# A mixture layer with its routing spread over the shared expert, and causal attention with one exponential for two heads

### What is the reference?

```python
sim = jnp.einsum('bhid,bhjd->bhij', q, k) * scale + bias          # causal attention
attn = jax.nn.softmax(jnp.where(causal_mask, mask_value, sim), axis=-1)
out = jnp.einsum('bhij,bhjd->bhid', attn, v)
...
logits = jnp.einsum('bsd,ed->bse', hidden_states, gate_w)         # mixture: 16 experts, cap 32
scores = jax.nn.softmax(logits, axis=-1).transpose(0, 2, 1)
topk_w, topk_idx = jax.lax.top_k(scores, cap)                     # each expert takes its 32 tokens
...
shared = jnp.einsum('bsf,df->bsd', gelu(gs) * us, Ws_d)           # gs, us: tokens @ Ws_g, Ws_u
return out + shared
```

### What does the change do?

In the mixture layers two blocks become one. Statistics are taken for two batches at a time, ScalarE makes the norm, and transposes, high and low parts and logits of all batches come first, the logits in one PSUM bank. Then the shared expert runs batch by batch, and VectorE does one slot of the routing ahead of each batch. In the causal attention GpSimd subtracts the shift for heads 0 and 1 in place, one exponential on ScalarE takes both heads, and the copy of head 1's transposes goes from VectorE to ScalarE. VectorE adds the projected output to the tokens earlier in its unit. The core of the diff, without the removed lines of the old mixture functions:

```diff
+        def below(b, g):
+            unit = GROUPS * b + g
+            pool.wait_ge(s["mx"], GH * unit + 2)
+            for cols, t in ((slice(0, 128), 0), (slice(128, CAUSAL), 1)):
+                two = prob[g % 2][:, 0:2, cols]
+                last = nc.gpsimd.tensor_tensor(two, two, shift[:, GH * (g % 2):GH * (g % 2) + 2, t:t + 1].broadcast_to(
+                    [128, 2, cols.stop - cols.start]), ALU.subtract)
+            last.then_inc(s["less"], 1)
...
+        def iteration(b, par):
+            for g in range(GROUPS):
+                below(b, g)
+                if g == 2 and not (isinstance(b, int) and b + 1 >= NB):
+                    lanes_of_q(b + 1, 1 - par)
+                if g == 3 and not (isinstance(b, int) and b + 2 >= NB):
+                    prep_n(b + 2)
...
-                    need(pe, s["ptv"], 2 * unit - 2)
-                    pe.wait_ge(s["ex"], GH * (unit - 1) + 2)
+                    need(pe, s["pta"], 3 * unit - 3)
+                    need(pe, s["ptv"], unit - 1)
+                    pe.wait_ge(s["ex01"], unit)
...
+        def exps_of_two(b, g):
+            act.wait_ge(s["less"], GROUPS * b + g + 1)
+            two = prob[g % 2][:, 0:2, :]
+            nc.scalar.activation(two, two, ACT.Exp, scale=-1.0).then_inc(s["ex01"], 1)
...
-                if attend:
-                    exps(b, g, 0)
...
+                n = behind(b, par, g, 1)
+                if n is not None:
+                    copy_p(n[0], n[2], 1, "tr1")
                 if attend:
-                    exps(b, g, 1)
                     exps(b, g, 2)
-                if (n := behind(b, par, g, 1)) is not None:
+                if n is not None:
                     copy_p(n[0], n[2], 3, "tr3")
                     copy_p(n[0], n[2], 2, "trh")
                 if attend:
+                    exps_of_two(b, g)
                     exps(b, g, 3)
...
+                if g == 3 and not first(b):
+                    dve.wait_ge(s["wo"], b)
+                    dve.wait_ge(s["xb"], b)
+                    tiles = bass.ds(2 * (b - 1), 2)
+                    nc.vector.tensor_tensor(x[:, tiles, :], x[:, tiles, :], K[2][:, 0:N].rearrange("p (t d) -> p t d", t=NH),
+                                            ALU.add).then_inc(s["x_done"], 1)
...
-                if g == 3 and not first(b):
-                    dve.wait_ge(s["wo"], b)
-                    dve.wait_ge(s["xb"], b)
-                    tiles = bass.ds(2 * (b - 1), 2)
-                    nc.vector.tensor_tensor(x[:, tiles, :], x[:, tiles, :], K[2][:, 0:N].rearrange("p (t d) -> p t d", t=NH),
-                                            ALU.add).then_inc(s["x_done"], 1)
                 if attend:
                     add_bias(b, g, 3)
                 if n is not None:
-                    copy_p(n[0], n[2], 1, "tr1")
                     copy_p(n[0], n[2], 0, "tr")
...
+        def norm(b):
+            act.wait_ge(s["rstd"], b // TWO + 1)
+            for t in range(NH * b, NH * b + NH):
+                last = nc.scalar.activation(xn_all[:, t, :], x[:, t, :], ACT.Identity, bias=offset[:, 1, t:t + 1],
+                                            scale=rstd[:, 1, t:t + 1])
+            last.then_inc(s["xn"], 1)
+        def high(b):
+            act.wait_ge(s["xt"], b + 1)
+            nc.scalar.copy(xt_hi[:, b, :], Y[b % 2][:, 0:N]).then_inc(s["xth"], 1)
+        act.wait_ge(s["w_loaded"], 48)
+        nc.scalar.copy(w_hi[:, :], w_in[:, :]).then_inc(s["split"], 1)
+        norm(0)
+        for b in range(NB):
+            if b + 1 < NB:
+                norm(b + 1)
+            high(b)
+        for b in range(NB):
+            act.wait_ge(s["gg"], b + 1)
+            need(act, s["hid"], b - 1)
+            nc.scalar.activation(act_g[b % 2][:, :, :], G[b % 2][:, :].rearrange("p (t s) -> p t s", t=FT),
+                                 ACT.Gelu).then_inc(s["gel"], 1)
+            if b == EXP_SLOT:
+                act.wait_ge(s["low"], 1)
+                nc.scalar.activation(low[:, :, :], low[:, :, :], ACT.Exp).then_inc(s["exped"], 1)
...
+        def softmax(step):
+            if step == 0:
+                dve.wait_ge(s["lg"], NB)
+                link(nc.vector.tensor_reduce(top[:, :], logits, AX.X, ALU.max))
+            if step == 1:
+                linked()
...
+        def routing(slot):
+            if slot < 5:
+                softmax(slot)
+            elif (slot - 5) % 3 == 0:
+                greatest((slot - 5) // 3)
+            elif (slot - 5) // 3 < ROUNDS:
+                find((slot - 5) // 3, (slot - 5) % 3 - 1)
+        stats(0)
+        stats(1)
+        dve.wait_ge(s["split"], 1)
+        nc.vector.tensor_tensor(w_lo[:, :], w_in[:, :], w_hi[:, :].bitcast(F32), ALU.subtract).then_inc(s["split"], 1)
+        for p in range(PAIRS):
+            if p + 2 < PAIRS:
+                stats(p + 2)
+            low_x(TWO * p)
+            low_x(TWO * p + 1)
+        for b in range(NB):
+            routing(b)
+            hidden(b)
+            if b > 0:
+                add(b - 1)
+        routing(NB)
+        linked()
+        nc.vector.tensor_copy(token[:, :, :], pos[:, :, :]).then_inc(s["placed"], 1)
+        add(NB - 1)
...
+        turn(0)
+        pe.wait_ge(s["split"], 2)
+        for b in range(NB):
+            if b + 1 < NB:
+                turn(b + 1)
+            logit(b)
+        pe.wait_ge(s["d_loaded"], 48)
+        for b in range(NB):
+            need(pe, s["hid"], b - 1)
+            up(b, G[b % 2], 0, "gg")
+            up(b, U[b % 2], F, "uu")
+            if b == W_SLOT:
+                pe.wait_ge(s["weighed"], 1)
+                for g in range(NG):
+                    for half in range(NH):
+                        tiles = weight[:, half, BG * g:BG * (g + 1), :].rearrange("p b e -> p (b e)")
+                        last = nc.tensor.transpose(W[:, N * g + 128 * half:N * g + 128 * half + 128], tiles, ident[:, :])
+                last.then_inc(s["turned"], 1)
+            if b > 0:
+                down(b - 1)
+        down(NB - 1)
         pe.wait_ge(s["placed"], 1)
```

More of the change, by code:

```diff
@@ L114, in causal_attention @@
     v_pad = [sb(f"v_pad{u}", [128, NH, H, LANE]) for u in range(2)]
-    prob = [sb(f"prob{n}", [128, CAUSAL]) for n in range(2 * GH)]
+    prob = [sb(f"prob{n}", [128, GH, CAUSAL]) for n in range(2)]
     shift = sb("shift", [128, 2 * GH, 2])
@@ L234, in _ @@
         deviations(slice(2 * NH, NT), NB, 3)
-        lanes_of_q(1, 1)
-        prep_n(2)
+        def iteration(b, par):
[5 more added lines that the diff above has]
+                    prep_n(b + 2)
+        iteration(0, 0)
         with pool.Fori(0, (NB - 4) // 2) as i:
             for u in range(2):
[L239 to L243, removed]
+                iteration(2 * i + 1 + u, (1 + u) % 2)
+        for b in range(NB - 3, NB):
+            iteration(b, b % 2)
     @blk.tensor
@@ L287, in attend_v @@
             unit = GROUPS * b + g
-            pe.wait_ge(s["pta"], 2 * unit + 2)
-            pe.wait_ge(s["ptv"], 2 * unit + 2)
+            pe.wait_ge(s["pta"], 3 * unit + 3)
+            pe.wait_ge(s["ptv"], unit + 1)
             if g == 0:
@@ L341, in iteration @@
                 elif n is not None and not first(b):
-                    pe.wait_ge(s["pta"], 2 * unit - 2)
+                    pe.wait_ge(s["pta"], 3 * unit - 3)
                 if g == 0 and prep:
@@ L359, in iteration @@
                 if n is not None:
-                    pe.wait_ge(s["ex"], GH * unit)
+                    pe.wait_ge(s["ex"], 2 * unit)
                     transpose_p(n[0], n[2], 3).then_inc(s["tr3"], 1)
@@ L418, in copy_p @@
             need(act, s["ot"], unit - 1)
-            nc.scalar.copy(prob_t[g % 2][1][:, i % 2, :], K[i][:, 0:CAUSAL]).then_inc(s["pta"], 1)
+            nc.scalar.copy(prob_t[g % 2][i // 2][:, i % 2, :], K[i][:, 0:CAUSAL]).then_inc(s["pta"], 1)
         high_x(0)
@@ L605, in expert_choice_ffn @@
         with ExitStack() as sub:
[L606 to L609, removed]
+            share_and_route(nc, tag + "s_", sub, x, ident, gate_w, ws_g, ws_u, ws_d, tokens, token, owner, batch, xn_all,
+                            entry, of_expert, of_batch, iota, place, E, F, FT, CAP, BG, NG, BQ, NQ)
         with ExitStack() as mid:
@@ L621, in expert_choice_ffn, with share_and_route @@
                 combine(nc, tag + "c_", sub, x, iota, entry, eo_all, E, CAP, BQ, NQ)
-def normalise_and_share(nc, tag, ctx, x, ident, gate_w, ws_g, ws_u, ws_d, tokens, token, logits, xn_all, iota, place,
-                        E, F, FT):
+def share_and_route(nc, tag, ctx, x, ident, gate_w, ws_g, ws_u, ws_d, tokens, token_of, owner, batch, xn_all,
+                    entry, of_expert, of_batch, iota, place, E, F, FT, CAP, BG, NG, BQ, NQ):
     sb = lambda name, shape, dt=F32: ctx.enter_context(nc.sbuf_tensor(tag + name, shape, dt))
@@ L629, in normalise_and_share @@
     C = 2 * F + E
+    TWO, TILES = 2, 2 * NH
+    PAIRS = NB // TWO
+    ROUNDS = CAP // 8
```

(198 more changed lines are left out.)

79 lines of the change are left out of this document (7 added, 72 removed).

### Where does the old version spend its time?

The page is one execution under the profiler, slowest core; times in us unless marked ns, Lnnn a source line. Parts: engine busy times, 40 slices in busy tenths (PEclk is TensorE's granted clock), DMA queues, the critical chain, the costliest instruction groups (busy, mean ns, idle before and its releaser), DMA issues. The chain is left out here.

```text
span 1388.4 us, 38564 instructions
## 1 busy us (share of the span) xinstructions
PE 1231.9 (89%) x13002; PEld 994.3 (72%) x13002; DVE 989.8 (71%) x3163; ACT 773.5 (56%) x2274; POOL 632.6 (46%) x713
## 2 busy tenths in 40 slices
PE   2999888996958998699999999999999997949996
PEld 1666666664954888578887888787887876936886
DVE  4888888887767448587777777777777764766456
ACT  1888888885325330566666666666666662316320
POOL 4222211211315220587777777777777763305210
PEclk9999999998978999899999999999999998969998
DMA  5000000000001210200000000000000000001302
GB/s 135 6 1 0 0 0 0 0 0 17 1 0 39 88 57 4 78 2 2 1 0 1 0 1 0 1 0 1 0 0 0 0 1 17 0 24 42 91 28 63
DMA packets 31650, 24.50 MB, mean 18 GB/s; under 512 B 3803, under 2 KB 29948, under 8 KB 31548
## 3 DMA queue, kind: packets, MB, share of 16 engines
q1 hardware_dynamic: 29020, 20.16, 5.0%
q10 hardware_dynamic: 2528, 3.15, 0.9%
HBM read 21.00 MB, written 2.29 MB: 17 GB/s over the span
## 5 line engine op out<-in xcount | busy, mean ns | idle before, releaser
L1424 ACT ACTIVATE b_prob<-b_S,b_shift 128x256 f32<-128x256 f32 x512 | 236.9, 481 | 197.7 <-DVE b_shift L1490 197.7
L1227 POOL TENSOR_TENSOR b_prob<-b_prob,b_r_sum 128x512 f32<-128x512 f32 x256 | 260.7, 1039 | 129.1 <-DVE b_r_sum L1497 128.7
L1490 DVE TENSOR_REDUCE b_shift<-b_S 128x2 f32<-128x512 f32 x256 | 158.9, 682 | 63.0 <-PE b_S L1304 62.9
L1313 PE MATMUL b_K<-identity,b_prob 128*128 128x128 f32 x1024 | 134.1, 277 | 8.2 <-DVE b_o_t L1509 3.4
L300 PE MATMUL a_K<-identity,a_prob 128*128 128x128 f32 x768 | 118.2, 279 | 14.8 <-DVE tokens L557 9.4
L223 POOL TENSOR_TENSOR a_q_lane<-a_qk,a_lane 128x1024 f32<-128x1024 f32 x16 | 30.3, 1893 | 217.1 <-ACT a_qk L393 217.1
L1313 PEld LDWEIGHTS b_K<-identity,b_prob 128*128 128x128 f32 x1024 | 111.6, 141 | 23.0 <-issue 14.5
L412 ACT ACTIVATE a_prob<-a_prob,a_shift 128x256 f32<-128x256 f32 x256 | 127.8, 499 | 0.0
L1328 PE MATMUL b_K<-b_prob_t,b_v 128*64 128x256 f32 x1024 | 124.6, 385 | 1.8 <-DVE b_prob_t L1502 1.8
L411 ACT ACTIVATE a_prob<-a_prob,a_shift 128x128 f32<-128x128 f32 x256 | 103.3, 403 | 38.7 <-DVE a_shift L488 27.2
L1424 ACT ACTIVATION_READ_ACCUMULATOR b_prob<-b_S,b_shift 128x1 f32 x512 | 108.5, 212 | 0.0
(11 more groups left out here) (220 smaller groups left out, 3227.6 us busy)
## 6 DMA issues: line engine op xcount, KB each, us to landing
f_w_w_in<-wg SPq DMA_DIRECT2D x32, 128.0 KB, 2.2
f_w_w_in<-wu SPq DMA_DIRECT2D x32, 128.0 KB, 2.1
f_w_w_down<-wd SPq DMA_DIRECT2D x32, 128.0 KB, 2.1
out<-tokens SPq DMA_DIRECT2D x1, 2048.0 KB, 8.7
a_bias<-a_bias_by_distance SPq DMA_DIRECT2D x32, 32.0 KB
a_bias<-a_bias_by_distance ACTq DMA_DIRECT2D x32, 32.0 KB
b_w_in<-b_wqk SPq DMA_DIRECT2D x1, 768.0 KB, 5.1
b_w_in<-b_wv SPq DMA_DIRECT2D x1, 512.0 KB
```

The lines of the kernel that those rows point to most:

```text
L1227: nc.gpsimd.tensor_tensor(prob[at][:, :, :], prob[at][:, :, :], r, ALU.mult).then_inc(s["scaled"], 1)
L1313: last = nc.tensor.transpose(K[i][:, N * kt + 128 * t:N * kt + 128 * t + 128], prob[at][:, t, 128 * kt:128 * kt + 128], ident[:, :])
L1424: last = nc.scalar.activation(prob[at][:, t, :], S[i][:, N * t:N * t + N], ACT.Exp, bias=shift[:, at, t:t + 1], accum_out=total[:, at, t:t ...
L1490: nc.vector.tensor_reduce(shift[:, at, :], S[i][:, :].rearrange("p (t k) -> p t k", t=NH), AX.X, ALU.max, negate=True).then_inc(s["mx"], 1)
```

### How long did it take before?

| | us |
|---|---|
| median of three runs | 1392.87 |
| the profiled execution, its span | 1390.2, 1388.4 |
| PE, VectorE (DVE), ScalarE (ACT), GpSimd (POOL) busy in the span | 1231.9, 989.8, 773.5, 632.6 |
| window 200 to 300 us, in the causal attention: PE, DVE, ACT, POOL busy | 89.6, 88.4, 84.1, 18.8 |
| window 360 to 380 us, norm and shared expert: PE, DVE, ACT, POOL busy of 20 us | 20.0, 15.7, 7.3, 8.0 |
| window 400 to 420 us, routing: PE, DVE, ACT, POOL busy of 20 us | 3.2, 15.7, 1.9, 0.7 |

### Faster or slower?

New time over old: 0.9761, so faster.

The changed kernel takes 1362.52 us, median of four runs (1359.19 to 1368.66), against 1393.42 us; the ratio is 0.9761 with a 95% interval of 0.9724 to 0.9798, some 31 us less. The profiled execution is the longest of the four, 1368.66 us with a span of 1366.9 us.

The account below looks back on a forecast made before the run. It took VectorE to hold the mixture's first phase and TensorE the shared expert; some 19 us from two mixtures and 5 us from attention gave 1392.9 - 24, or 1369 us, between 1350 and 1384 us.

Parts of the forecast that it names:

- 5 us for the attention: Causal attention: total gain counted from the moved copy, at 0.1 us a unit over 64 units.
- 19 us for the mixtures: Two mixture layers: 8 us saved in each, plus 1 to 2 us each from the gather's start.
- the copy is mostly hidden: Attention: VectorE loses a 0.5 us copy per unit, but its copies end at 204.05, the scores at 204.12; little gain.
- 0.1 us a unit: Attention: gain expected in each of 64 units from VectorE's lost copy, counted as 5 us in all.
- The rival: Attention: GpSimd hop and joint exponential late for head 1's transposes; 0.6 us a unit, near 1412 us; slower 0.09.
- forecast at 72 us: One mixture layer, first statistics to the gather's first matmul: 72 us in place of 79.5.
- the first phase: Mixture's statistics, transposes and logits: held by VectorE, 2.4 us a pair, eight pairs and pipeline filling about 25 us.
- Second phase and tail: Mixture: shared expert 16 x 2.4, or 38 us, routing fitted in, 4 us exponential wait; then 5 us tail.
- a wait on the routing's exponential: Mixture's second phase: 4 us added for waiting on the exponential with its two table loads.
- The 1 to 2 us for a gather that starts behind a busy TensorE: Gather after each mixture: 1 to 2 us more saved because TensorE has not idled before it.

### Why was the prediction right in sum and wrong in its terms?

The main cause of the measured 31 us is the causal attention: its stage ends 17.9 us earlier (320.35 against 338.25 us). The two mixture layers give the rest, 5.8 us each on average; the new layers with the old attention took 1381.9 us against 1396.9 us. The forecast of 1369 us had it the other way round, 5 us for the attention and 19 us for the mixtures, and the two errors offset one another, which is luck: 7 us too little gain in all.

- **The step that failed in the attention was "the copy is mostly hidden", since VectorE's two copies end as the scores do.** That is true of VectorE's next unit and was checked for that waiter alone. A second one stands directly behind the scores: TensorE's product with v, which waits for all the copies, VectorE's and ScalarE's. In the kernel before it started 1.05 us after the scores' start on average, held by ScalarE's copies in two units of four and by VectorE's in one; now it starts after 0.87 us, held by neither. With one copy put back on VectorE alone the copies end 0.06 us before the scores, the product starts 1.01 us after the scores' start in place of 0.87 us, a unit takes 4.58 us in place of 4.44, and the attention ends 8.2 us later. (The forecast's 0.1 us a unit would be 6.4 us over 64 units, not the 5 that it counted; a unit gained 0.33 us between 100 and 300 us.)
- **The joint exponential was counted as nothing.** With heads 0 and 1 apart again, and the copy left on ScalarE, that engine was busy 190 of 200 us in place of 168, and the attention ended 5.4 us later; the order of its work was kept, so this is the price of the separate exponentials. The change also moves the exponentials of heads 0 and 1 behind ScalarE's copies, for which the product waited in half of the units before; what that order is worth by itself was not tried.
- **The earlier sum was not counted.** Put back alone, it costs 4.9 us; moved alone in the kernel before, it brought 1 to 2 us. Alone it only hands TensorE's wait over: 7.0 us of waiting for the sum between 100 and 300 us are gone, and the wait for the normalisation behind it goes from 4.2 to 8.3 us. The three pieces taken back one by one make 18.5 us, and the stage gained 17.9; since the pieces lean on one another, and the new order was in place each time, this is no proof that nothing else counts.
- **The rival, a slower kernel because the hop over GpSimd and the joint exponential come late, did not occur.** Among what ScalarE's activations on the probabilities waited for in the whole attention of the changed kernel (us, times), GpSimd's result stands once, and TensorE's transposes (last line) waited once for an exponential:

```profile
  DVE a_shift L510: 17.0, 34
  POOL a_prob L233: 1.7, 1
...
  PEld a_K L315: 0.2, 1
```

- **The mixture was forecast at 72 us and took 75.9 us in the profiled run; the term that was mis-sized is the first phase, 25 us against 29.3.** The step was that the phase of statistics, transposes and logits is held by VectorE. VectorE was busy 16.4 of the 29.3 us; TensorE, at a granted clock of 0.50, took 1.62 us for a batch. In a kernel with extra matmuls a few batches of this phase went through in 1.25 us each while the clock was full, so the half clock costs some 16 x (1.62 - 1.25), or 5.9 us a layer, as an estimate from these rows; the shared expert's first batches (3.60 against 2.29 us) come on top. The forecast had no term for the clock. The Trainium skill, page "TensorE: Matmul & The Clock Gate", Part 1, has the gate open after sustained activity of TensorE. This trace does not agree: TensorE was busy without a gap from 328.0 us, and the clock stayed at 0.50 until 359.0 us; the measurement decides.
- **Second phase and tail came out as forecast, the second phase in part by luck**: 41.7 and 4.9 us against 42 and 5. The 42 was 38 for 16 batches of the shared expert, with the routing hidden behind them, and 4 for a wait on the routing's exponential. The routing is hidden. The wait is there, on ScalarE's timeline two table loads around one exponential, and on TensorE's (last line) a gap of 1.30 us:

```profile
360.57 0.60 ACT L726 ACTIVATE f_s_act_g<-f_s_G 128x512 f32<-128x512 f32 x1 [2.47 <-PE f_s_G L865]
361.19 1.28 ACT L730 ACT_TABLE_LOAD   x1
362.48 0.63 ACT L730 ACTIVATE f_s_low<-f_s_low 128x512 f32<-128x512 f32 x1
363.13 1.28 ACT L726 ACT_TABLE_LOAD   x1
364.43 0.60 ACT L726 ACTIVATE f_s_act_g<-f_s_G 128x512 f32<-128x512 f32 x1
...
364.82 1.16 PE L873 MATMUL f_s_Y<-f_s_w_down,f_s_hid 128*128 128x128 f32 x8 [1.30 <-DVE f_s_hid L752]
```

  The two batches around it took 3.85 and 2.74 us in place of 2.29, so the wait cost some 2 us, not 4. The rest of the allowance went into the first shared batches at half clock.
- **The 1 to 2 us for a gather that starts behind a busy TensorE do not show.** The first gather did begin at a clock of 1.00, where it was 0.50 until 424.8 us before. But from the gather's first load to the rotary attention's took 136.5 us before and 137.5 us after; over all traces it is 136.5 and 138.3 with the old mixture and 135.5 to 140.0 with the new one.

### What carries over to other kernels?

Before a piece of work is called hidden, list everyone who waits for its result: a copy that ends just before one waiter starts may be the last thing that another waits for, and which engine's copy comes last can differ from unit to unit. Three small edits of one loop were worth 5 to 8 us each together, and one of them alone 1 to 2 us: price them by taking them back from the end state. Work gathered into a phase of its own runs at the clock that phase gets, so a phase of transposes and narrow matmuls should be priced at both levels.

### What did the runs show of the hardware that was not expected?

TensorE's granted clock stayed at 0.50 from 318.1 to 359.0 us in the changed kernel, though from 326 to 351 us TensorE was busy 24.3 of 25 us with transposes and the logits' 16-column matmuls; it rose in the shared expert, whose 256-column matmuls began at 353.28 us. The second layer has the same stretch, from 1147.5 to 1181.6 us. With ten matmuls of 256 columns ahead of the phase and three more in each batch it rose at 326.4 us, fell at 333.3 us without a pause of TensorE ahead of it, and rose again in the shared expert at 367.4 us. One of that kernel's four runs took 1360.35 us at a mean clock of 0.975, the others 1376.1 to 1380.9 us at 0.958 to 0.962; that the clock held through the phase in that one run is not shown, since it was not traced. What makes the clock fall stays open.
